# Attention cores with a maximum: the product of probabilities and values in two halves of the query columns, and row pairs moved behind them

**Profile.** How to read it: one execution, slowest core, us unless ns; L and a number is a source line. 1 busy time by engine, 2 the same in 40 slices (tenths; PEclk the granted TensorE clock), 3 DMA queues, 4 the chain that set the end, 5 groups by cost and what they waited for, 6 DMA issues and landing times. The chain is left out here.

```text
span 4635.9 us, 69153 instructions
## 1 busy us (share of the span) xinstructions
PE 3642.8 (79%) x22426; PEld 1831.1 (39%) x22426; DVE 2788.8 (60%) x4379; ACT 2783.4 (60%) x5286; POOL 1623.2 (35%) x1702
## 2 busy tenths in 40 slices
PE   3888867965998597688884289994788888639998
PEld 2233335741223474233332267772122222226776
DVE  5766745444665645566664754446888888374444
ACT  2566644755886375266663068872577777507777
POOL 0122215742221475212120268881000000027887
PEclk8899977987999699799997589997799999859999
DMA  3101000014322000101000100002000000000000
GB/s 94 28 23 29 23 20 1 0 36 91 61 46 37 19 0 24 56 22 29 22 22 1 41 1 1 0 5 78 15 22 15 22 15 15 22 21 1 0 0 19
DMA packets 81822, 113.42 MB, mean 24 GB/s; under 512 B 25830, under 2 KB 59532, under 8 KB 80244
## 3 DMA queue, kind: packets, MB, share of 16 engines
q1 hardware_dynamic: 81144, 109.67, 8.9%
q0 software_dynamic: 384, 0.08, 0.0%
HBM read 79.26 MB, written 29.94 MB: 24 GB/s over the span
## 5 line engine op out<-in xcount | busy, mean ns | idle before, releaser
L1815 POOL TENSOR_TENSOR f_low<-f_hs,f_high 128x512 fp32r<-128x512 f32 x832 | 1073.3, 1291 | 404.6 <-ACT f_high L1766 366.4
L1801 DVE TENSOR_TENSOR f_hs<-f_h,f_psS 128x512 f32<-128x512 f32 x832 | 572.3, 688 | 720.7 <-ACT f_h L1772 719.7
L974 DVE TENSOR_REDUCE a_halfmax<-a_row 128x2 f32<-128x1024 f32 (+3 forms) x768 | 705.8, 956 | 319.8 <-PE a_row L813 161.3
L935 ACT ACTIVATE a_prob<-a_st 128x512 f32<-128x512 f32 (+3 forms) x1536 | 645.4, 496 | 269.1 <-PE a_st L873 268.1
L1772 ACT ACTIVATE f_h<-f_psH,f_b 128x512 f32<-128x512 f32 x832 | 573.6, 689 | 275.2 <-PE f_psH L80 267.6
L974 DVE TENSOR_REDUCE b_halfmax<-b_row 128x2 f32<-128x1024 f32 x512 | 601.6, 1221 | 135.7 <-PE b_row L803 135.7
L935 ACT ACTIVATE b_prob<-b_st 128x512 f32<-128x512 f32 x1024 | 533.0, 605 | 138.0 <-PE b_st L873 137.0
L1766 ACT ACTIVATE f_high<-f_hs 128x512 fp32r<-128x512 f32 x832 | 517.9, 622 | 0.9 <-DVE f_hs L1801 0.9
L873 PE MATMUL a_st<-a_Q,a_K 51*128 51x512 bf16 (+3 forms) x1536 | 360.8, 341 | 122.6 <-ACT a_prob L935 113.4
L78 PE MATMUL f_psY<-f_high,f_W2h 128*128 128x512 f32 x832 | 404.0, 486 | 2.6 <-POOL f_low L1815 2.6
L773 POOL TENSOR_SCALAR_AFFINE_SELECT a_prob<-a_prob 128x512 f32<-128x512 f32 x256 | 162.5, 635 | 623.8 <-ACT a_prob L935 623.8
(11 more groups left out here) (349 smaller groups left out, 4971.1 us busy)
## 6 DMA issues: line engine op xcount, KB each, us to landing
a_Q<-scratch_q SPq DMA_DIRECT2D x384, 32.0 KB
f_stage<-in_f_W SPq DMA_DIRECT2D x4, 2304.0 KB, 9.0
b_Q<-scratch_ql SPq DMA_DIRECT2D x108, 64.0 KB
b_K<-scratch_kl SPq DMA_DIRECT2D x108, 64.0 KB
scratch_q<-a_piecesq SPq DMA_DIRECT2D x48, 128.0 KB
scratch_k<-a_piecesk SPq DMA_DIRECT2D x48, 128.0 KB
a_K<-scratch_k SPq DMA_DIRECT2D x64, 96.0 KB
b_Q<-scratch_q SPq DMA_DIRECT2D x192, 32.0 KB
```

What stands on the lines that cost most here:

```text
L935: nc.scalar.activation(prob[:, s % RING_P, j, q0:BW], st[n % ST][:, q0:BW], ACT.Exp, scale=scale).then_inc(st_read, 1)
L974: nc.vector.tensor_reduce(halfmax[:, v % 2, pr::HG // 2, qt, half], row[n % RS][:, :, 0:width], AX_X, ALU.max).then_inc(row_read, 1)
L1801: nc.vector.tensor_tensor(hs[:, k % RA, :], h[:, k % RA, :], psG[(NE * p + e) % 2][:, :], ALU.mult).then_inc(hs_ready, 1)
L1815: nc.gpsimd.tensor_tensor(low[:, k % RH, :], hs[:, k % RA, :], high[:, k % RH, :].bitcast(F32), ALU.subtract).then_inc(low_ready, 1)
```

**Timings so far.**

| | us |
|---|---|
| time, median of 3 | 4633.53 |
| the profiled execution, and its span | 4637.6, 4635.9 |
| PE busy, whole span | 3642.8 |
| DVE busy, whole span | 2788.8 |
| ACT busy, whole span | 2783.4 |
| core of a0, 200 to 650 us: PE, DVE, ACT busy | 380.66, 281.40, 299.48 |
| core of a1, 1950 to 2450 us: PE, DVE, ACT busy | 423.67, 330.94, 323.67 |
| core of b1, 3248 to 3950 us: PE, DVE, ACT busy | 609.66, 584.43, 507.14 |

**Reference program.**

```python
w = einsum('bhqd,bhkd->bhqk', q, k) / sqrt(8)
w = softmax(where(mask, w, -big), axis=-1)      # b1: no mask
a = einsum('bhqk,bhkd->bhqd', w, v)
x = x + (swapaxes(a, 1, 2).reshape(B, S, E) @ Wp + bp)
```

**Change tried.** The product of a step is written in two halves: query columns below 256 behind the first pair of scores (part 0), the rest in part 2, behind the second pair. This holds for steps with one product whose first column lies below 256: 4 of 12 steps in a causal core, 12 of 16 in b1. The weights that spread the row pairs go from 2, 2, 4 to 4, 0, 4, so that no row pair stands in part 1.

```diff
-    parts = [... for part, cost in enumerate((2, 2, 4))]
+    parts = [... for part, cost in enumerate((4, 0, 4))]
...
-            def through_v(u, s, general):
+            def through_v(u, s, general, first=True, second=True):
...
+                lo, hi = q0 if first else BW // 2, BW if second else BW // 2
                 for j in range(HG):
-                    mm = pe.matmul(acc[VW * j:VW * (j + 1), q0:BW], A["V"][u % 2][:, kt, j, :],
-                                   prob[:, s % RING_P, j, q0:BW], start=kt == 0, stop=last)
-                mm.then_inc(pv_done, 1)
+                    mm = pe.matmul(acc[VW * j:VW * (j + 1), lo:hi], A["V"][u % 2][:, kt, j, :],
+                                   prob[:, s % RING_P, j, lo:hi], start=kt == 0, stop=last and second)
+                if second:
+                    mm.then_inc(pv_done, 1)
...
+            def in_halves(s):
+                return len(values[s]) == 1 and steps[values[s][0] % NS][2] < BW // 2
...
                             if part == 0 and len(values[s]) > 1:
                                 value_at(u, values[s][0], general)
+                            elif part == 0 and in_halves(s):
+                                value_at(u, values[s][0], general, second=False)
                         elif values[s]:
-                            value_at(u, values[s][-1], general)
+                            value_at(u, values[s][-1], general, first=not in_halves(s))
```

More of the change, by code:

```diff
@@ L136, in beside_of @@
 def beside_of(steps, rows):
-    parts = [(s, part, (BW - q0) * cost) for s, (_, _, q0, _) in enumerate(steps) for part, cost in enumerate((2, 2, 4))]
+    parts = [(s, part, (BW - q0) * cost) for s, (_, _, q0, _) in enumerate(steps) for part, cost in enumerate((4, 0, 4))]
     beside = [[[] for _ in range(3)] for _ in steps]
@@ L845, in through_v, with value_at @@
                 last = s + 1 == NS or steps[s + 1][0] != qb
+                lo, hi = q0 if first else BW // 2, BW if second else BW // 2
                 for j in range(HG):
-                    mm = pe.matmul(acc[VW * j:VW * (j + 1), q0:BW], A["V"][u % 2][:, kt, j, :],
-                                   prob[:, s % RING_P, j, q0:BW], start=kt == 0, stop=last)
-                mm.then_inc(pv_done, 1)
-            def value_at(u, t, general):
+                    mm = pe.matmul(acc[VW * j:VW * (j + 1), lo:hi], A["V"][u % 2][:, kt, j, :],
+                                   prob[:, s % RING_P, j, lo:hi], start=kt == 0, stop=last and second)
+                if second:
+                    mm.then_inc(pv_done, 1)
+            def value_at(u, t, general, first=True, second=True):
                 if t >= 0:
-                    through_v(u, t, general)
+                    through_v(u, t, general, first, second)
                 elif u > 0:
-                    through_v(u - 1, NS + t, general)
+                    through_v(u - 1, NS + t, general, first, second)
+            def in_halves(s):
+                return len(values[s]) == 1 and steps[values[s][0] % NS][2] < BW // 2
             for kind, b in before:
```

**Outcome.** The edit saved 2.9% of the run time.

The changed kernel took 4503.57 us (median of 4 runs, 4501.01 to 4509.61) against 4638.07 us in the runs beside it: a ratio of 0.9712, 95% interval 0.9689 to 0.9736. That is 134 us less, where about 50 were forecast and 4540 was the lower bound.

The account below looks back on a forecast made before the run. The prediction took VectorE to set the unmasked core's step after the change. It took 42 us there and 10 us in the causal cores, together about 50 us, off 4633.5 us: 4583 us, range 4540 to 4628.

Parts of the forecast that it names:

- The loop in b1: In the unmasked core: fourth score waits for a slot, product holds TensorE about a microsecond; products start 2.67 us apart.
- The new pace: In the unmasked core: VectorE's 2.36 us plus slack sets a 2.45 us step, 0.22 us less, 42 us in all.
- The wait that was read too small: In the unmasked core: the fourth score of a step waits 0.31 us for the first exponential, with three score slots.
- The price of the split: On TensorE: two halves cost 138 ns more for each split step, absorbed by the waits in the unmasked core.
- The causal cores: In the two causal cores: 128 split steps gain a net 0.08 us each, 10 us, as TensorE is busier there.
- The way it could have gone wrong: Across three cores: TensorE sets the pace; 320 split steps pay 138 ns, 44 us, ending 4678 us; slower had 0.09.

**Why the prediction was wrong.**

The direction was right, and so was the wait in the unmasked core (b1) that the change removes. The pace after the change was given to the wrong engine, and both terms of the sum were too small: 42 us for b1, which gained 77.8, and 10 us for the two causal cores, which gained 54.5. The change gained 134 us where 50 were forecast, and the range ended at 4540 us against 4503.6 measured. The main cause of the gain is in b1: there the halves with scores between them bring 77 of the 134 us. With the halves alone, and the row pairs' weights as they were, that core took 647.8 us against 725.1; with both halves side by side behind the second score pair it took 723.7 us, and with the whole product behind the first score pair 722.7 us.

- **The loop in b1.** The prediction said that the fourth score waits for a slot, and that the whole product then holds TensorE while nothing starts. This is right. From the first score to the fourth 1.12 us pass, for lack of a fourth slot, then 0.32, 1.00 for the product, and some 0.22 for a row pair: 2.67 us. With the product in two parts the step takes 2.24 us. No run changed the number of slots, so that part of the loop is read from the timeline; what stands between the scores was tested.
- **The new pace: the step that failed in b1.** The prediction let VectorE set the pace at 2.45 us, so a split step would gain 0.22 us; it gained 0.43. Two errors lie in that. The 2.36 us was the length of a group of two reductions up to the end of the second, which is not the rate: fifteen reductions in a row took 17.06 us, so with 1.22 for the last they start (17.06 - 1.22) / 14 = 1.13 us apart, 2.26 us a step. And VectorE does not set the pace anyway, though it comes close to it: with reductions of 0.69 us in place of 1.22 (half the columns left out of the maxima) a unit of the changed kernel at full granted clock took the same 40.52 us. Nor does ScalarE: its exponentials can start 0.49 us apart, 1.95 us a step. It is TensorE's own work, 2.24 us with no wait in it. The Trainium skill, "Perfetto Trace Analysis", "Summary: the profiler window per engine type", has the VectorE window run up to the write's acknowledgement; the trace agrees in that a record of 1.22 us repeats every 1.13.
- **The wait that was read too small.** The idle time of 0.31 us beside the fourth score counts from the modelled end of the third, 0.38 us after its start. From start to start the third and fourth score lie 0.68 us apart, where a pair without a wait starts side by side. TensorE had 0.68 us of slack in a step, not 0.31, and of this 0.25 paid for the split. The Trainium skill, "Perfetto Trace Analysis", "Tensor Engine Instruction (MATMUL, LD_WEIGHTS)", calls TensorE's end estimated, which fits what the starts show here.
- **The price of the split.** The prediction took 138 ns from the mean lengths of single records, 2 x 391 - 644. Halves side by side cost next to nothing: the product takes 1.00 us either way, and b1 723.7 us against 723.9 with it whole. Apart, they cost 2 x 0.57 - 1.00 = 0.14 us and about 0.1 us for a second passage from scores to a product. The number came out near the first of these by luck, not because the means measure it. The Trainium skill, "TensorE: Matmul & The Clock Gate", "The mechanism", says that each 32x32 tile of the array can hold other weights and compute on another output slice, and that tiles overlap. The trace agrees, as 8 records with a mean of some 620 ns fit into 1.00 us; so single lengths don't add.
- **The causal cores: the larger miss.** The prediction gave each of their 128 split steps a net 0.08 us, 10 us in all, since TensorE was said to be busier there, and the new weights of the row pairs nothing. TensorE was not busier there: it was busy for 85% of the time in these cores and for 87% in b1. They gained 54.5 us, at nearly the same granted clock (0.95 and 0.92 before, 0.94 and 0.93 after). Scores had waited 113 us for ScalarE there, and waited 45 after. At a like clock, 0.94 or 0.95, a unit of four split steps took 32.41 us before, 31.79 with the weights alone, 30.71 to 31.28 with the halves alone and 30.72 with both: the halves bring 1.1 to 1.7 us where 0.3 were forecast, the weights 0.6 where none was. The whole kernel took 4587.8 us with the weights alone (ratio 0.9874), but a part of that goes with a higher granted clock in the causal cores (0.96 and 0.95). Why the weights help is read from the order and these waits (no row pair stands between the second score pair and the product any more); no run isolates it.
- **The way it could have gone wrong**, TensorE paying 138 ns for each of 320 split steps (44 us) with no wait given back, did not occur: TensorE does pace b1 now, but from a level 0.43 us a step lower.

**What to carry to other kernels.**

Where an engine runs a fixed order, add up a loop from start to start: which instruction waits for a slot, and all that stands behind it until the slots fill again. Here the long block was best cut where the other engine would run dry. Cut without anything put between the pieces it gained nothing, and moved whole to another place in the same loop 0.9 of 45.1 us a unit. Take rates from long runs of starts, not from the lengths of one or two records, and give every edit of an order its own term, even one that looks like tidying. Compare like stretches at like granted clock: a unit of a0 before the change took 30.89 us at 1.00 and 32.41 at 0.95, more than the weights brought.

**What was not expected of the hardware.**

- Cutting four fp32 products of 512 columns into eight of 256 (16 records in place of 8) costs next to nothing when they follow each other: 1.00 us from start to the next instruction in both, and 45.16 us against 45.08 for a unit.
- A reduction of 128x1024 in two rows has a record of 1.22 us and repeats every 1.13 us.
- A product begins 0.31 to 0.33 us after the start of a score pair, where a row pair begins 0.22 us after it; a second such passage in each step is part of what the split costs.
- The second causal core, a1, took 14.5 us more than the first, a0, before the change (515.8 and 501.3 us) and the same time after it (481.2 and 481.4 us). Most of this goes with the granted clock, 0.92 and 0.95 before and 0.93 and 0.94 after: before the change the first 13 units of a1 took 32.5 to 34.1 us at 0.90 to 0.95, where every third one of a0 had 1.00 and took 30.9. Why the same order of instructions was granted different clocks stays open.
